# Cross-attention and FP4 FFN on eight cores: fp32 K and Q kept on chip in 32-row groups, one exp per head

**Trace summary.** One profiled execution on the slowest core, in us unless ns is written; L12 is line 12 of the kernel. 1 busy time (PEld: TensorE's weight loads), 2 busy tenths in 40 slices (PEclk: granted clock), 3 DMA queues, 4 the chain that ended last, 5 costly groups with the idle time before them and its releaser, 6 DMA issues.

```text
span 202.3 us, 2800 instructions; the slowest of 8 cores (195.0 to 202.3 us)
## 1 busy us (share of the span) xinstructions
PE 151.0 (75%) x1011; PEld 73.8 (36%) x1011; DVE 125.7 (62%) x304; ACT 91.8 (45%) x119; POOL 47.2 (23%) x53
## 2 busy tenths in 40 slices
PE   7076799000899940199994799999999489689794
PEld 2023246000654310034341634443443178245573
DVE  2387378200477991039696179799899528948970
ACT  0033587000529950069996079656599322221230
POOL 6095235000051460000933110200002003002800
PEclk9757999755599995569999799999999958789999
DMA  4988157998441699511000000000000000000000
GB/s 104 238 228 331 18 178 168 192 150 174 139 133 67 123 173 185 143 62 40 0 3 5 6 0 3 0 2 3 0 0 3 5 6 2 26 0 0 28 29 26
DMA packets 7028, 15.14 MB, mean 75 GB/s; under 512 B 968, under 2 KB 4056, under 8 KB 6620
## 3 DMA queue, kind: packets, MB, share of 16 engines
q1 hardware_dynamic: 7004, 14.85, 30.6%
HBM read 11.95 MB, written 2.90 MB: 73 GB/s over the span
## 4 chain that ended last, share of the span: by engine, by line
PE 47%; DMA 18%; SPq 15%; DVE 8%; issue 5%; POOL 3%; ACT 1%; POOLq 0%; DVEq 0%
PE score L877 22%; SPq L256 15%; PE o_ps L877 14%; DMA q_aug<-c_scr 7%; DMA q_scr<-qpart 7%; PE bankC L877 6%; DMA xres<-x 3%; PE bankA L877 3%; DVE xn L595 3%; PE score L1003 1%; POOL wgu_raw L442 1%; POOL wgu_raw L440 1%; DVE stat L651 1%; PE score L890 1%; DVE qsc L551 1%
## 5 line engine op out<-in xcount | busy, mean ns | idle before, releaser
L488 ACT ACTIVATE prob<-score 128x1024 f32<-128x1024 f32 x64 | 65.4, 1024 | 43.6 <-PE score L877 39.8
L877 PE MATMUL score<-q_aug,k_aug 97*128 97x256 bf16 x256 | 41.3, 287 | 27.4 <-DMA q_aug<-c_scr 27.1
L877 PEld LDWEIGHTS score<-q_aug,k_aug 97*128 97x128 bf16 x256 | 20.7, 101 | 57.2 <-DMA q_aug<-c_scr 28.0
L877 PE MATMUL o_ps<-prob,v_aug 128*17 128x256 f32 x512 | 40.7, 392 | 0.1
L877 PE MATMUL score<-cT,wkT 128*128 128x512 f32 x16 | 10.4, 798 | 5.7 <-DMA bk<-b_k 5.7
L877 PEld LDWEIGHTS o_ps<-prob,v_aug 128*17 128x17 f32 x512 | 8.6, 96 | 16.5 <-issue 13.0
L551 DVE TENSOR_REDUCE wsc<-wgu_raw 128x44 f32<-128x704 f32 x4 | 3.4, 881 | 17.4 <-DMA wgu_raw<-w_gate_up 17.4
L718 DVE TENSOR_TENSOR oc<-oT,oden 32x128 f32<-32x128 f32 (+1 forms) x36 | 13.5, 376 | 0.7
L712 DVE STREAM_TRANSPOSE oT<-o_ps 128x256 f32<-128x256 f32 (+1 forms) x9 | 3.7, 413 | 16.3 <-PE o_ps L877 16.2
L405 POOL TENSOR_TENSOR wgu_raw<-wgu_raw,wrs 128x704 f32<-128x704 f32 x4 | 6.0, 1508 | 27.9 <-DVE wrs L679 27.9
L410 POOL TENSOR_TENSOR wgu_raw<-wgu_raw,wsc 128x704 f32<-128x704 f32 x4 | 6.7, 1688 | 24.3 <-DVE wgu_raw L568 24.3
(11 more groups left out here) (186 smaller groups left out, 236.5 us busy)
## 6 DMA issues: line engine op xcount, KB each, us to landing
k_scr<-kpart SPq DMA_DIRECT2D x6, 256.0 KB
k_aug<-k_scr SPq DMA_DIRECT2D x4, 384.0 KB
wgu_raw<-w_gate_up SPq DMA_DIRECT2D x2, 704.0 KB, 20.5
cT<-ctx_t SPq DMA_DIRECT2D x2, 512.0 KB, 9.3
mask_half<-mask SPq DMA_DIRECT2D x1, 1024.0 KB, 10.4
prob<-mask SPq DMA_DIRECT2D x1, 1024.0 KB, 12.2
k_aug<-k_scr SPq DMA_DIRECT2D x4, 256.0 KB
q_scr<-qpart SPq DMA_DIRECT2D x6, 128.0 KB
```

What stands on the lines that cost most here:

```text
L488: nc.scalar.activation(prob[:, s % NPROB], score[s % 2][:], ACT.Exp, scale=DK ** -0.5).then_inc(exp_done, 1)
L877: return nc.tensor.matmul(out, lhsT, rhs, start=start, stop=stop)
```

**Old kernel.**

| what | us |
|---|---|
| time, median of 3 (lowest to highest) | 201.2 (201.12 to 204.46) |
| span of the profiled execution, slowest core | 202.3 |
| spans of the eight cores | 195.0 to 202.3 |
| PE busy, 1011 matmuls | 151.0 |
| DVE busy | 125.7 |
| ACT busy | 91.8 |
| POOL busy | 47.2 |

**Reference program.**

```python
x = x + xattn(layernorm(x), ctx, ctx, mask)        # softmax(q k^T / 4) v, then w_o, with biases
x = x + ffn(layernorm(x), w_gate, w_up, w_down)
# ffn: gate, y = fp4_linear(x, w_gate), fp4_linear(x, w_up);  fp4_linear(silu(gate) * y, w_down)
# fp4: scale = max(|block|)/6; round |x|/scale to {0, .5, 1, 1.5, 2, 3, 4, 6}, times sign and scale
```

**Modification.** K and Q stay in fp32 on the chip: four heads of one parity lie in the four 32-row groups of a 128-row tile, with the other parity's rows of Q set to zero. There are no halves: a set is four heads, 512 queries and one key tile, 32 sets in all. Each head has its own score bank from a ring of six and its own exp of 128x512, whose bias is the head's shift; a bank is released after each exp. There is one output bank. The second half of the heads is projected during attention. VectorE does the weight rounding alone and in pairs of pieces; all four token tiles follow the attention. Host layout and load order change as well.

```diff
@@ sizes
-    STEPS = HALVES * G * KT
+    PAR = 2
+    GH = P // 32
+    G = MT * PAR
+    SETS = G * KT
+    RING = 6
+    NPROB = 3
...
+    F_STEPS = [("op", 0), ("op", 1), ("op", 2), ("op", 3), ("tq", 0)] + gate_up(0) + [("tq", 1)] + gate_up(1) + turned(0) + \
+        [("dn", 0), ("tq", 2)] + gate_up(2) + turned(1) + [("dn", 1), ("tq", 3)] + gate_up(3) + turned(2) + [("dn", 2)] + \
+        turned(3) + [("dn", 3)]
...
@@ loads on sync
-            def load_rows(g):
-                hs, m = slice(GH * g, GH * (g + 1)), g // (G // MT)
-                rows = [sum(PAIRS[:e]) * DK for e in range(NPART + 1)]
-                sp.wait_ge(k_stored[m], 16 * NPART)
-                for e, n in enumerate(PAIRS):
-                    load(k_aug[rows[e]:rows[e + 1], hs, :], k_scr[0:n, :, hs, :].rearrange("e d h n -> (e d) h n"), aug_ready[g])
-                sp.wait_ge(q_stored[m], 16 * NPART)
-                for e, n in enumerate(PAIRS):
-                    src = q_scr[e, :, hs, :].rearrange("d h n -> d (h n)").unsqueeze(0).to_broadcast([n, DK, GH * S])
-                    load(q_aug[rows[e]:rows[e + 1], hs, :].rearrange("p h n -> p (h n)"), src, aug_ready[g])
-                sp.wait_ge(c_stored[m], 16)
-                load(q_aug[KROWS:KAUG, hs, :], c_scr[hs].unsqueeze(0), aug_ready[g])
-            for m in range(MT):
-                store_parts(m)
-                for g in range(G // MT * m, G // MT * (m + 1)):
-                    load_rows(g)
-                    if g < 2:
-                        cols = slice(DC * I * g, DC * I * (g + 1))
-                        load(wgu_raw[:, cols], io["w_gate_up"][:, cols], wgu_loaded[g])
+            load(xres[:, 0:2, :], io["x"][:, 0:2, :], x_loaded[0])
+            load(cT[:, 0], io["ctx"][:, 0], ctx_loaded[0])
+            load(xres[:, 2:4, :], io["x"][:, 2:4, :], x_loaded[1])
+            load(cT[:, 1], io["ctx"][:, 1], ctx_loaded[1])
+            load(wvT[:], io["w_v"], wv_loaded)
+            load(bv[:], io["b_v"].partition_broadcast(P), bv_loaded)
...
@@ scalar
-            def exp_step(s):
-                act.wait_ge(qk_done, s + 1)
-                if s == 1:
-                    act.wait_ge(mask_seen, HALVES)
-                if s >= NPROB:
-                    act.wait_ge(pv_done, s - NPROB + 1)
-                nc.scalar.activation(prob[:, s % NPROB], score[s % 2][:], ACT.Exp, scale=DK ** -0.5).then_inc(exp_done, 1)
+            for s in range(GH * SETS):
+                t, j = divmod(s, GH)
+                m, par = divmod(t // KT, PAR)
+                act.wait_ge(qk_done, s + 1)
+                if s % (GH * KT * PAR) == 0:
+                    act.wait_ge(b_ready, m + 1)
+                if t >= NPROB:
+                    act.wait_ge(pv_done, t - NPROB + 1)
+                h = PAR * j + par
+                nc.scalar.activation(prob[:, t % NPROB, j, :], score[:, s % RING, :], ACT.Exp, scale=SCALE,
+                                     bias=bsh[:, m, h:h + 1]).then_inc(exp_done, 1)
...
+                    nc.scalar.activation(xq[:, t, :], bank[:, 0:D], ACT.Identity, bias=negm[:, t:t + 1]).then_inc(xc_ready, 1)
...
@@ vector
+            def weight(ks):
+                u = ks[0] // 2
+                dve.wait_ge(wgu_loaded[u] if u < 2 else wd_loaded, 16)
+                tiles = []
+                for i, k in enumerate(ks):
+                    b, nb, raw, _ = piece(k)
+                    tiles.append((raw, wsc[:, b:b + nb], wrs[:, b:b + nb], qm[:, i, 0:raw.shape[1]], (1.0 / 6.0, UNTIE)))
+                rounded(tiles, dve_chain)
+                count[0] += len(ks)
+                dve.wait_ge(dve_chain, count[0])
+                for k in ks:
+                    _, _, raw, dst = piece(k)
+                    nc.vector.transpose(dst, raw).then_inc(wgu_ready if k < NWP else wd_ready, 1)
...
+            def parity(m):
+                for par in range(PAR):
+                    nc.vector.tensor_scalar(qz[:, m, par, :], qf[:, m, :], pm[:, par:par + 1], None, ALU.mult).then_inc(qz_ready, 1)
...
+            def keep_k1(n):
+                dve.wait_ge(k1_filled, n + 1)
+                dst, sq = (kT[:, 1, 512 * n:512 * (n + 1)], ksq[:, 1, 512 * n:512 * (n + 1)]) if n < 2 else (qf[:, 1, :], qsq[:, 1, :])
+                b = MT + 1 if n < 2 else 1
+                nc.vector.tensor_scalar(dst, bankM[:], bqk[:, b:b + 1], None, ALU.add).then_inc(k1_kept, 1)
+                dve.wait_ge(k1_kept, n + 1)
+                nc.vector.tensor_tensor(sq, dst, dst, ALU.mult).then_inc(k1_squared, 1)
...
+            def o_step(g, q0=0, q1=S):
+                m, par = divmod(g, PAR)
+                dve.wait_ge(pv_done, KT * (g + 1))
                 t1, t2 = (o[:, q0:q1].rearrange("p (c r) -> p c r", r=32) for o in (oT, oc))
                 den = oden[:, q0 // 32:q1 // 32]
+                turn = nc.vector.transpose(oT[:, q0:q1], o_ps[:, q0:q1])
+                link(turn)
+                if q1 == S:
                     dve.sem_inc(o_free, 1)
                 link(nc.vector.reciprocal(den.unsqueeze(2), t1[:, :, DK:DK + 1]))
+                link(nc.vector.tensor_tensor(t2[:, :, DK * par:DK * (par + 1)], t1[:, :, 0:DK],
+                                             den.unsqueeze(2).to_broadcast([P, (q1 - q0) // 32, DK]), ALU.mult))
+                if par == 1:
+                    nc.vector.transpose(on[:, m, q0:q1], oc[:, q0:q1]).then_inc(o_norm, 1)
...
-            layernorm_x()
-            for st, _ in P_STEPS:
-                if st[0] != "tx" and st not in beside:
-                    p_step(st)
-            weight_scales(0)
-            p_step(("vp", 2))
+            dve.wait_ge(head_ready, 1)
+            nc.vector.tensor_reduce(pm[:], headsum[:].rearrange("p (a b) -> p b a", b=PAR), AX.X, ALU.add)
+            normalise(0)
+            normalise(1)
+            scaled(0)
+            scaled(1)
+            dve.wait_ge(xt_filled, 2)
+            nc.vector.tensor_copy(xT[:, 1, :], score[:, 1, :]).then_inc(xt1_kept, 1)
+            peak_of(1, 0, 0, bankM)
+            dve.wait_ge(q_kept, 1)
+            parity(0)
+            peak_of(2, 0, 1, score[:, 3, :])
+            peak_of(3, 0, 2, bankM)
+            spread(0)
+            keep_v(0)
+            shifts(0)
+            keep_v(1)
+            keep_v(2)
+            keep_v(3)
+            keep_v(4)
+            keep_v(5)
+            keep_v(6)
+            keep_v(7)
+            weight((0, 1))
+            o_step(0)
+            keep_k1(0)
+            weight((2, 3))
+            keep_k1(1)
+            keep_k1(2)
+            dve.wait_ge(k1_kept, 3)
+            parity(1)
+            for n, col in ((4, 0), (5, 1), (6, 2)):
+                peak_of(n, 1, col, bankM)
+            spread(1)
+            shifts(1)
+            o_step(1)
+            look(0)
+            look(1)
             flag_inputs()
-            p_step(("vp", 3))
-            weight_scales(1)
-            weight_round((0, 1))
-            o_step(0)
-            p_step(("fl",))
-            weight_turn(0)
-            o_step(1)
-            weight_round((2, 3))
+            flag_out()
+            weight((4, 5))
             o_step(2)
-            weight_turn(1)
-            weight_scales(2)
-            weight_turn(2)
-            weight_turn(3)
-            o_step(3)
-            general(0)
-            project(0)
-            project(1)
-            inputs((0, 1))
-            o_step(4)
-            weight_round((4,))
-            hidden(0, (0,))
-            weight_turn(4)
-            hidden(0, (1,))
-            hidden(0, (2,))
-            hidden_quantised(0)
-            hidden(1, (0,))
-            o_step(5)
-            hidden(1, (1,))
-            hidden(1, (2,))
-            hidden_quantised(1)
-            weight_round((5,))
-            o_step(6)
-            for q0 in range(0, SH, P):
-                o_step(STEPS // KT - 1, q0, q0 + P)
-            general(1)
-            project(2)
-            weight_turn(5)
-            project(3)
-            inputs((2,))
-            inputs((3,))
-            hidden(2, (0,))
-            hidden(2, (1,))
-            hidden(2, (2,))
-            stages(hidden_parts(2), 0, UNITS + 3, h_powers)
-            hidden(3, (0, 1, 2))
-            stages(hidden_parts(3), 0, QSTAGES, hq_ready, 2)
+            for q0 in range(0, S, 256):
+                o_step(3, q0, q0 + 256)
+            general(flag_of(dve))
+            for t in range(TT):
+                project(t)
+            inputs((0, 1), 2)
+            inputs((2, 3), 2)
+            for t in range(TT):
+                for ch in range(len(CH)):
+                    hidden(t, ch)
+                hidden_quantised(t)
...
@@ tensor
-            def qk(s):
-                hf, r = divmod(s, G * KT)
-                g, kt = divmod(r, KT)
-                if hf == 0 and kt == 0:
-                    pe.wait_ge(aug_ready[g], NAUG)
-                    pe.wait_ge(kones_ready[g], 1)
-                if s < 2:
```

(310 more changed lines are left out.)

684 lines of the change are left out of this document (173 added, 511 removed), and 3 rows, old and new, of the table P_STEPS.

**Predicted.** ScalarE's exps were to pace attention and VectorE the tail: first exp at 23 us, 88 us of exps and 23 us of stalls end attention near 135; 72 us behind it make 207 us, range 192 to 222.

**Outcome.** Change in run time: +2.7%.

The changed kernel takes 207.05 us (median of 5, 206.87 to 207.66), the kernel before 202.79 us in the same comparison (median of 5, 201.12 to 206.32). The ratio is 1.0274, 95% interval 1.0209 to 1.0339: slower by 2.7%. In some executions the cores of one die run at a lower granted clock and take longer; the ratios compare the undisturbed executions alone, so they are not quotients of the medians.

The account below looks back on a forecast made before the run.

Parts of the forecast that it names:

- First exp at about 23 us: Head of the kernel: x lands at about 7 us, then layernorm, projections and norms put the first exp at about 23 us.
- the transfer that holds the chain for 15.1 us: Last transfer of the K and Q round trip through DRAM, placed ahead of attention; the change removes that round trip.
- 88 us of exps without stalls: Attention on ScalarE, which sets the pace: 128 exps of 512 elements at 0.69 us each, 88 us in all.
- The four row groups overlap on TensorE: Attention: row groups overlap like PV's column groups, so about 2 us of TensorE hide under 2.75 us of ScalarE per set.
- 23 us behind VectorE's jobs: 4, 12 and 7: Attention: TensorE waits behind 14 us rounding jobs; first and third delay the output bank (4, 7 us), second K projection (12).
- the second job: Second VectorE weight-rounding job of two pieces, during attention: keeps the next K projection in its bank, some 12 us.
- the third place: Third VectorE weight-rounding job, during attention: delays release of the only output bank; first and third cost some 4 and 7 us.
- 72 us behind attention: 12, 52 and 8: Tail: 12 us for last output step, branch and projections, 52 for four token tiles on VectorE, 8 for last product and store.
- the work per token tile: Tail, VectorE per tile: 2.3 us for the gate, 7.4 for rounding the hidden row, 3.2 for the inputs.
- The strongest way to the other side, 184 us if the stalls vanish: Attention: ScalarE and the ring of banks absorb VectorE's long jobs, the 23 us vanish; faster by over 2% had 0.27.

**Why the prediction was right.**

207 us were forecast, with the change slower, and 207.05 measured. The path was right; that the sum hit to a tenth is luck, since its terms were off by several us each way and offset each other. The main cause: the new kernel starts attention 26.2 us earlier, but does all four tiles of the FFN behind it (28.1 us more between the last exp and the end), and loses 25.0 us of attention in which TensorE, in order, stands behind VectorE's weight rounding (medians over the cores). That the stalls decide the sign is shown by the kernel with VectorE's order alone changed: 186.9 us, where the kernel before takes 205.64 on the same chip (ratio 0.9168, 0.8948 to 0.9387). The tail's 28.1 us are read from the traces and the code; no run isolates them.

- **First exp at about 23 us.** Measured 22.6 us as the median over the cores, 48.8 before, but 25.9 us on the slowest core: x was to land at 7 us and landed at 11.2 there. The kernel before let TensorE wait 27.1 us for the transfers of Q, 15.1 us before its first exp and 12.0 inside attention; after has no such wait. The prediction put the transfer that holds the chain for 15.1 us ahead of attention, while it starts at 69.9 us, 18 us after the first exp.
- **88 us of exps without stalls.** The size is right, 83.9 us from the first exp to the start of the last with VectorE's weight jobs only put in another order, but it has another make-up. An exp of 128x512 lasts 696 ns, near the 0.69 us assumed, but back to back they follow each other closer: the 128 keep ScalarE busy for 75.7 us, 0.59 us each. ScalarE was to pace every set; in those sets of the first eight that carry the V projection TensorE paces, with scores, projection and PV in a row, 1.07 + 1.06 + 0.98 = 3.1 us a set, and in the three that carry the second projection of K and Q it takes 1.07 + 1.92 + 0.98 = 4.0 us. The two errors offset each other.
- **The four row groups overlap on TensorE.** So they do, 1.07 us for a set's eight score records.
- **23 us behind VectorE's jobs: 4, 12 and 7.** With the jobs only put in another order attention is 25.0 us shorter, so the sum holds, but the split was off and two errors hide in it. Without the second job's rounding attention is 7.9 us shorter, so the second job costs 8 us instead of 12, and the first and third together 17 instead of 11. The first error is the overlap: a job was taken at 14 us and lasts 12.3, and at the second place TensorE still has work for 6.7 us of it, so it waits only 6.2 us. The second error is that only waiting was counted. TensorE waits 5.0, 6.2 and 7.5 us, 18.6 in all, and behind each wait it runs at half clock. At the third place the first PV takes 1.91 us against 1.05 undisturbed and the next scores 2.02 against 1.22; over the three places that is about 2.9, 2.3 and 2.0 us, some 7 us (an estimate from such pieces). 18.6 and 7 come to about the 25 measured. The Trainium skill, page "TensorE: Matmul & The Clock Gate", part 1, tells of a throttled state at 1.2 GHz into which an idle TensorE falls back; the granted clock of 0.50 behind the waits agrees.
- **72 us behind attention: 12, 52 and 8.** Measured 13.6, 46.4 and 8.2, together 68.2 us on the slowest core (136.9 to 205.1 us). VectorE was to set the middle part; from 150.5 to 196.9 us it waits for 2.3 us in all, and with 7.0 us of its passes left out the tail shrinks by 4.8 us, while its waits for ScalarE's values of the gate grow from 2.3 to 6.2 us. The term that was mis-sized is the work per token tile, 11.6 us instead of 12.9.
- **The strongest way to the other side, 184 us if the stalls vanish.** They do not vanish by themselves: the ring of six banks holds one and a half sets of four, and TensorE waits all the same. But without the rounding of the FFN weights the kernel takes 182.9 us, and with it in another order 186.9.

Attention ends at 136.9 us where 135 were forecast, the tail is 68.2 instead of 72, and the time holds 1.8 us that lie outside the core's span and stood in no term: so 207 came out.

What stays open: whether the tail's 28 us could be had back by running token tiles beside attention. With no halves of queries, every token needs the last group of heads; that was not tried. The two more tiles account for 23 us at 11.6 us each (an estimate); where the other 5 us come from stays open.

**What to carry to other kernels.**

When an engine that is idle half of the time takes over long jobs, look at what the others wait for in its order, not at its share: the same 38 us of weight jobs (12.3, 12.3 and 13.2 us in the chain) cost 25 us of attention as three jobs of two pieces, and none taken piece by piece in another order. Cut such jobs to pieces no longer than the slack of the next buffer release, and put releases first; both were done at once here, and no run shows either alone. And a wait of TensorE can cost more than its length: behind waits of 5.0, 6.2 and 7.5 us it had a granted clock of 0.50 for some 4 us.

**What the runs showed of the hardware that was not expected.**

Exps of 128x512 overlap on ScalarE: in the kernel with VectorE's weight jobs in another order they last 700 ns each, yet 56 of them between 80 and 113 us need 32.6 us, 582 ns apiece. So two exps of half the width cost 1.16 us, less than the 0.69 us apiece that was assumed. Exps of 128x1024 in the kernel before last 1.02 us and do not overlap: 12 in a row take 13.1 us, 1.10 us apiece, with TensorE nearly as busy beside them. Against that the split costs 0.07 us a pair. The row of the 56 exps, by form, and that of the 12 (timeline: start us, us, then as before):

```profile
L290 ACT ACTIVATE prob<-score,bsh 128x512 f32<-128x512 f32 x56 | 32.6, 700 | 0.0
...
60.42 13.14 ACT L488 ACTIVATE prob<-score 128x1024 f32<-128x1024 f32 x12 [1.80 <-PE score L877]
```
